# Last stage of a graph network: transposed counts made by casting and transposing transfers in place of TensorE

**Profile.** One profiled execution on the slowest core, in us unless ns is written; L12 is line 12 of the kernel. 1 busy time (PEld: TensorE's weight loads), 2 busy tenths in 40 slices (PEclk: granted clock), 3 DMA queues, 4 the chain that ended last, 5 costly groups with the idle time before them and its releaser, 6 DMA issues. The chain is left out here.

```text
span 3245.8 us, 64970 instructions
## 1 busy us (share of the span) xinstructions
PE 3119.4 (96%) x17606; PEld 2555.3 (79%) x17608; DVE 2231.7 (69%) x5604; ACT 1578.2 (49%) x3180; POOL 1357.3 (42%) x1428
## 2 busy tenths in 40 slices
PE   7799999999999999999998989999999999999899
PEld 6588888888888888888886767777666888888787
DVE  7688888888888888888876989993544333345322
ACT  2366666666666666666664777741111101111444
POOL 2577777777777777777752222210000000000000
PEclk9899999999999999999999999999999999999899
DMA  4555555555555555555546888876545666676454
GB/s 158 163 166 161 162 164 164 163 162 162 164 164 163 164 162 165 164 163 163 164 127 200 254 256 258 265 235 224 165 153 192 223 216 220 229 248 229 142 202 161
DMA packets 298078, 605.52 MB, mean 187 GB/s; under 512 B 43377, under 2 KB 134858, under 8 KB 297994
## 3 DMA queue, kind: packets, MB, share of 16 engines
q1 hardware_dynamic: 198048, 320.90, 31.9%
q0 software_dynamic: 73952, 235.03, 23.8%
q10 hardware_dynamic: 25994, 48.53, 4.1%
HBM read 493.97 MB, written 110.32 MB: 186 GB/s over the span
## 5 line engine op out<-in xcount | busy, mean ns | idle before, releaser
L982 PE MATMUL bank<-parts,ring 128*128 128x512 f32 x2500 | 636.8, 404 | 4.0 <-ACT bank L1267 2.1
L982 PEld LDWEIGHTS bank<-parts,ring 128*128 128x128 f32 x2500 | 461.5, 189 | 112.6 <-issue 16.1
L624 POOL DMA_INDIRECT msgs<-rows_out,sidx x416 | 411.0, 988 | 152.1 <-issue 95.4
L617 POOL DMA_INDIRECT p_in<-p_tab,gidx x416 | 400.3, 962 | 139.8 <-issue 98.7
L617 POOL DMA_INDIRECT q_in<-q_tab,gidx x416 | 400.0, 961 | 126.7 <-issue 124.9
L679 PE MATMUL bank<-hidden1h,w1h 128*108 128x512 f32 x936 | 407.4, 435 | 2.0 <-DVE hidden2l L867 2.0
L679 PE MATMUL bank<-w2h,hidden2h 108*128 108x256 f32 x1248 | 404.0, 324 | 0.0
L680 PE MATMUL bank<-hidden1l,w1h 128*108 128x512 f32 x936 | 369.2, 394 | 0.0
L681 PE MATMUL bank<-hidden1h,w1l 128*108 128x512 f32 x936 | 368.0, 393 | 0.0
L1124 PE MATMUL bank<-at_dst,at_src 128*128 128x320 f32 x1088 | 324.6, 380 | 36.9 <-DVE at_src L1096 29.8
L786 ACT ACTIVATE hidden2h<-bank,b1c 108x512 fp32r<-108x512 f32 (+1 forms) x312 | 214.5, 688 | 297.6 <-PE bank L695 297.6
(11 more groups left out here) (258 smaller groups left out, 6114.7 us busy)
## 6 DMA issues: line engine op xcount, KB each, us to landing
ring<-counts SPq DMA_DIRECT2D x500, 320.0 KB, 3.6
R_buf<-msgs SPq DMA_DIRECT2D x544, 130.0 KB, 3.0
counts<-cells ACTq DMA_DIRECT2D x125, 320.0 KB, 3.2
eT<-in_edge_T SPq DMA_DIRECT2D x104, 256.0 KB, 3.0
ring<-counts SPq DMA_DIRECT2D x25, 960.0 KB, 6.5
ring<-counts SPq DMA_DIRECT2D x25, 640.0 KB, 4.5
p_in<-p_tab,gidx POOLq DMA_INDIRECT x416, 3.2
q_in<-q_tab,gidx POOLq DMA_INDIRECT x416, 3.2
```

The source lines that it names most:

```text
L617: pool.indirect_dma_start(out=rows_in[:, z, c], out_offset=None, in_=tab[:], in_offset=bass.IndirectOffsetOnAxis(ap=gidx[:, z, which, c:c ...
L624: pool.indirect_dma_start(out=msgs[:], in_=rows_out[:, z, c], in_offset=None, out_offset=bass.IndirectOffsetOnAxis(ap=sidx[:, z, c:c + 1], ...
L982: mm = pe.matmul(psum[i].rearrange("p (w c) -> p w c", w=2), ring[:, m % SLOTS, i * P:(i + 1) * P].bitcast(dt), parts[sides(k)[0]][:, :, a ...
```

**Old kernel.**

| | us |
|---|---|
| median of 3 runs (lowest, highest) | 3245.65 (3242.16, 3247.39) |
| profiled execution, its own time | 3247.51 |
| its span in the trace | 3245.8 |
| PE busy in it | 3119.4 (96%) |
| last sums of layer 3 end at | 2995.4 |
| products of the last stage start at | 3027.5 |

**Reference program.**

```python
x = _layernorm(x + _L0_gnn_ref(x, edge_attr_128, src, dst, ...))
x = _layernorm(x + _L1_gnn_ref(x, edge_index, ...))
x = _layernorm(x + _L2_gnn_ref(x, edge_index, ...))
x = _layernorm(x + _L3_gnn_ref(x, edge_index, L3_gnn_W, L3_gnn_b))

def _L3_gnn_ref(x, edge_index, W, b):
    row, col = edge_index[0], edge_index[1]
    h = x @ W + b
    agg = segment_sum(h[col], row, num_segments=n)
    return agg * inv_deg[:, None]
```

**Modification.**

`EXACT` falls from 2048 to 256: up to that count two-byte floats are exact, and above it the other branch, in float32, runs as a spare path. A DRAM tensor `counts_b` (25 x 128 x 3200, two bytes) is added. In each layer POOL issues casting transfers from `counts` to it, one node tile each (`narrow`), seven in layers 0 to 2 and four in layer 3, each held until a number of sums is done and the one before has landed. After its last count load SP issues 25 transposing transfers, one at a time, into two buffers in `R_buf`. ACT widens them to float32 in four buffers (`widened`, which also waits until the products four tiles before are done), and `turn` is gone from this branch. `products` cycles through four banks, and four source tiles stand in `P_LAST` and `A_LAST` among the last node steps. DVE writes normalized tiles to `own` itself, so the copies `o` go. The loops of the last stage are written out.

```diff
-EXACT = 2048
+EXACT = 256
+        counts_b = nc.dram_tensor("counts_b", [T, P, NP], BF16)
...
-            P_LAST = ("00 01 02 03 tr0 04 pr0 05 06 tr1 10 pr1 11 tr2 12 pr2 13 tr3 14 pr3 15 tr4 16 pr4").split()
-            A_LAST = ("00 01 02 03 s0 o0 x0 04 s1 y0 o1 05 06 x1 s2 10 y1 o2 11 x2 s3 12 y2 o3 13 x3 s4 14 y3 o4 15 "
-                      "x4 16 y4").split()
+            P_LAST = ("00 01 02 03 04 10 11 tr0 12 pr0 13 14 tr1 20 pr1 21 22 23 tr2 24 pr2 30 31 tr3 32 pr3 33 34 tr4 "
+                      "pr4 05 06 15 16 25 26 35 36").split()
+            A_LAST = ("00 01 02 03 04 05 06 10 s0 11 x0 12 13 s1 y0 14 15 16 20 x1 21 22 s2 y1 23 x2 24 s3 y2 25 26 30 31 "
+                      "x3 32 s4 y3 33 34 x4 35 36 y4").split()
...
+                    for n in range(T):
+                        z = n % 2
+                        if n < 2:
+                            sp.wait_ge(S["ev"], 3 * T + (NP + D - 1) // D)
+                            slot_free(sp, 4 * B * T - SLOTS + TURNED[z] - TB)
+                        else:
+                            sp.wait_ge(S["gh"], T + QN * (n - 1))
+                        sp.wait_ge(S["cast"], 16 * T)
+                        if n > 0:
+                            sp.wait_ge(s_A[TURNED[1 - z]], 16 * (uses(TURNED[1 - z]) + (n - 1) // 2 + 1))
+                        sp.dma_start_transpose(turned_b[z], counts_b[n]).then_inc(s_A[TURNED[z]], 16)
...
+                    def narrow(a, tiles):
+                        pool.wait_ge(S["g"], tiles)
+                        wait(pool, S["cast"], 16 * a)
+                        pool.dma_start(counts_b[a].rearrange("p (b c) -> p b c", b=B), rows_v[:, a]
+                                       ).then_inc(S["cast"], 16)
...
+                        for j in range(7 if k < 3 else 4):
+                            narrow(7 * k + j, k * T + 3 * j + 4)
...
+                        if q == 0:
+                            pe.wait_ge(S["ev"], SUMS - TB + z + 1 if n < 4 else SUMS + n - 3)
+                        if n == 0 and q == QN - 2:
+                            pe.wait_ge(S["vt"], SUMS)
+                        pe.wait_ge(S["gh"], T + QN * n + q + 1)
...
+                    def widened(n, q):
+                        z = n % 2
+                        act.wait_ge(s_A[TURNED[z]], 16 * (uses(TURNED[z]) + n // 2 + 1))
+                        act.wait_ge(S["g"], SUMS + max(n - 3, 0))
+                        at_q = slice(4 * q, tiles_of(q).stop)
+                        act.copy(AT_exact[n % 4][:, at_q].bitcast(F32R), turned_b[z][:, at_q]).then_inc(S["gh"], 1)
...
-                        v.tensor_scalar(tile[:, i], tmp, mv[:, i, 0:1], rstd[:, i:i + 1],
+                        v.tensor_scalar(own[:, t], tmp, mv[:, i, 0:1], rstd[:, i:i + 1],
```

More of the change, by code:

```diff
@@ L1372, in build, with tiles_of @@
             f_o = [sem(f"f_o{i}") for i in range(2)]
[L1373 to L1377, removed]
-            QN = (T + 3) // 4
[L1380 to L1388, removed]
+            bU = psum[0:4]
+            AT_exact = [parts[1][:, w].rearrange("p a c -> p (a c)")[:, x * NP:(x + 1) * NP]
+                        .rearrange("p (s n) -> p s n", s=T) for w in range(2) for x in range(2)]
+            AT_full = 4 * [R_buf[:, NP:2 * NP].rearrange("p (s n) -> p s n", s=T)]
+            QN = (T + 3) // 4
+            def tiles_of(q):
+                return range(4 * q, min(4 * q + 4, T))
             with nc.Block() as block:
@@ L1498, in products, with turn @@
                             mm.then_inc(S["g"], 1)
[L1500 to L1504, removed]
[L1505 to L1532 removed]
+                    def turn(n, q):
+                        if q == 0:
+                            pe.wait_ge(s_A[0], 16 * (uses(0) + n + 1))
+                        wait(pe, S["gh"], T + QN * n + q)
+                        for s in tiles_of(q):
+                            mm = pe.transpose(psum[5][:, (s - 4 * q) * P:(s - 4 * q + 1) * P], row[:, s * P:(s + 1) * P],
+                                              ident[:])
+                        mm.then_inc(S["gt"], 1)
                     turned = {}
@@ L1636, in _ @@
                             if s.isdigit():
-                                turned_out(int(s[0]), int(s[0]), int(s[1]), AT_exact, F32R)
+                                widened(int(s[0]), int(s[1]))
                             else:
                                 step(3, B - 1, s[0], int(s[1]))
-                        last_stage(AT_exact, F32R, True)
+                        for n in range(4, T):
+                            for q in range(QN):
+                                widened(n, q)
+                            root(n - 4)
+                            store(n - 4)
+                        for n in range(T - 4, T):
+                            root(n)
+                            store(n)
                     with act.Else():
                         tiles(3, B - 1)
-                        last_stage(AT_full, F32, False)
+                        for n in range(T):
+                            wait(act, S["gt"], T + QN * n)
+                            act.dma_start(row.rearrange("p (b c) -> p b c", b=B), rows_v[:, n]).then_inc(s_A[0], 16)
+                            for q in range(QN):
+                                turned_out(n, q)
+                            root(n)
+                            store(n)
                     act.wait_ge(f_o[0], 16 * (T // 2 + 1))
@@ L1655, in summed @@
                         v.wait_ge(S["g"], n + 1)
[L1656 removed]
+                        wait(v, S["gt"] if n < T + TB else S["tr"], n - TB + 1)
                         wait(v, S["ev"], n)
```

161 lines of the change are left out of this document (48 added, 113 removed).

**After the run.** Change in run time: -2.6%.

| | before | after |
|---|---|---|
| median, us (lowest, highest; runs) | 3246.52 (3242.16, 3247.56; 4) | 3162.41 (3157.70, 3163.48; 4) |
| span of the profiled execution, us | 3245.8 | 3161.2 |
| last sums of layer 3 end at | 2995.4 | 2982.4 |
| last product of the last stage ends at | 3239.7 | 3153.4 |

The changed kernel takes 0.9741 of the time, 95% interval 0.9724 to 0.9757: 84.1 us less, where 71.4 were forecast. The table shows at once that the difference from the forecast isn't in the last stage alone: 13.0 us are gone before it begins.

A forecast was written before the change was run, and what follows sets the result against it. PE was taken as the bound, its turns as avoidable work. Seam ending at 3040, 21 tiles at 6.11 (128.3 us) and 6.1 at the end gave span 3174.4, 71.4 less: 3174 us, own range 3155 to 3200 (0.58).

The forecast's parts named there:

- Copies `o`: ACT's 50 copies of 0.4 us, said to hide beside sums; removal gives only a slightly shorter chain at the seam.
- Turns: Steady last stage: without PE's turns each tile costs 6.11 us instead of 8.59, 2.48 us less.
- Seam: Layer 3 to last stage: node tiles 7 us apart, fifth `tr` at 3031, left-over sets end at 3040.
- Rival C: Seam: PE's short waits keep the clock at 0.50, +20 us, 3194; counted into the forecast's own range.
- End: From the last product to the end of the span: stays 6.1 us, as before.
- The sum: Whole span: 3174.4 us, 71.4 less than before; median 3174 us.
- What must hide: ACT: Last stage: widening 0.618 us, ACT 5.3 us of a tile's 6.11; at 0.812 ACT would bound, 8 us more.
- Transposing transfers: Last stage: each lands in 5.6 us, hidden under 6.11; range 4.9 to 13.4 us.
- rival A: Last stage: transposing transfers become the bound, slower beyond t = 10.2 us; chance 0.12 for t 7.1 to 10.2, 0.11 beyond.
- Casts: Layers: 25 casts at 4.5 to 6.8 us of all engines fit in 272 us free; costed at nothing.
- rival B: Layers: casts take engines from count loads, saving gone at c = 13.7 us per cast; chance mild 0.08, in earnest 0.07.
- D: Branch not taken (a count over 256, so float32 runs) or the seam swallows the gain; no separate chance given.

The follow-up runs named there:

- e1_own_only: Kernel before, with only DVE writing normalized tiles to `own` itself and ACT's 50 copies gone: 3233.20 us, ratio 0.9957.
- e2_copies_back: Changed kernel with the 25 copies of layer 0 put back on ACT, with DVE's waits for them: 3177.69 us, ratio 0.9791.
- e8_order: Changed kernel with only the order of PE's and ACT's steps at the seam altered, first `tr` two sets earlier: 3149.63 us, ratio 0.9702.
- e3_no_overlap: Changed kernel with all products and widenings of the last stage behind the last node steps: 3166.35 us, ratio 0.9755.
- e4_turn_twice: Changed kernel with every transposing transfer done twice in series to the same place: 3276.33 us, ratio 1.0089.
- e5_plain_load: Changed kernel with a plain load of the same bytes in place of each transposing transfer, counts not turned: 3158.29 us, ratio 0.9730.
- e11_two_in_flight: e10_roots with a transposing transfer waiting only for its buffer, so two can be under way: 3146.65 us, ratio 0.9689.
- e10_roots: e8_order with ACT's root and store of a tile after the widening three tiles later, not four: 3149.29 us, ratio 0.9698.
- e6_cast_twice: Changed kernel with every casting transfer done twice in series to the same place: 3163.65 us, ratio 0.9745.

**Why the prediction was right or wrong.**

**Copies `o`: the step that failed.** "The copies `o` (50 of 0.4 us on ACT) hid beside sums, so they give nothing but a slightly shorter chain at the seam." They gave 12 to 13 us in layer 0. e1_own_only and e2_copies_back show it from both sides: a layer 0 12.0 us shorter than before with nothing else of the change, and one of 257.5 us instead of 244.5 with the copies back. The shorter chain at the seam came too, with 2.0 us in e1_own_only. In layer 0 PE's linear step waits for ACT's `T_buf`, so ACT is on the path there, and a copy in the order between `s` and `g`, with a wait for DVE ahead of it, is paid for. The share of ACT (41.3 of 250 us in the earlier trace rows) told of an engine with time to spare; PE's waits by line, which were not read for the layers, told of the order. ACT spends 10.1 us of layer 0 on the copies and waits 13.7 us for DVE ahead of them; how much of the loss is the copies' own time, and how much these waits and those of DVE that go with the copies, was not tried apart. The step's other half, sums that end near 2995, fell with it.

**Turns.** They are gone, as said. The 6.11 us for a tile was mis-sized: it is the length of a group of 25 that stands alone, the end of its last matmul included. In a stretch a tile takes 25 x 0.233 = 5.83, so the turns had cost 2.76 and not 2.48. The Trainium skill (TensorE: Matmul & The Clock Gate, Step-by-step: what each phase is for) says that the drain of one matmul overlaps the fill of the next; by that rule a single group counts the last drain and a stretch doesn't, and the trace agrees in direction, with 6.11 - 5.83 = 0.28 us more for the group that stands alone.

**Seam.** With 13.0 us off for layer 0, the forecast was 3018 for the fifth `tr`, 3022 for the last sets and 3027 for their end; measured 3019.4, 3023.1 and 3030.9. The pitch of 7 us was about right in size (7.4) and wrong in its cause: I put it down to the amount of work on ACT, and e8_order does the same work at 4.9 and 4.0. Rival C, the clock, was part of it, with half clock from 3011 to 3019 and at the last sets; idle time and clock together came to 3.9 us over the forecast, not to 20. So the overlap was worth 4 us as written (3166.35 - 3162.41, e3_no_overlap) and 17 in a better order (3166.35 - 3149.63).

**End.** 6.1 us was forecast and 7.8 measured: DVE takes up the last tile 0.6 us after PE's last product, since the norms behind the last widening follow at 2.88 us each. From the issue of the last store to the end of the span it is 4.2 us instead of 3.0; what fills the other 1.2 was not tried and stays open.

**The sum.** 3174.4 - 13.0 (layer 0) + 3.9 (seam) - 5.8 (21 tiles to 3153.4, 122.5 us instead of 128.3) + 1.7 (end) = 3161.2, the span measured. So the whole difference from the forecast is layer 0's; that the other three misses come to nothing together is luck.

**What must hide: ACT.** 0.618 us taken and 0.616 measured for a widening. In steady running PE waits for none.

**Transposing transfers.** 5.6 us taken, 5.4 measured; rival A didn't come. Its mechanism was real: e4_turn_twice shows the pace go over to the transfers, and e8_order shows the chain on them once PE begins its last sets 13 us earlier. The upper end, 54 ns for each piece of 256 bytes, was too dear: 0.679 x 16 x 100 / 54944 = 20 ns. The 54 ns are a store's packet, and that carries 3.07 MB / 3120 = 984 bytes. The Trainium skill (DMA: Bandwidth & Descriptors, Specifications) gives 512 bytes as the least for full rate; e5_plain_load agrees in direction, for the same bytes hold the engines 4.0 us in pieces and 2.5 in runs, though there the turning is gone as well as the pieces. The Trainium skill (same page, Latency and other measured facts) states 261 GB/s for a transposing transfer, 3.1 us by my estimate; that is more than was seen here, where 0.82 MB in 4.0 us of engine time is 205 GB/s.

**Casts.** 4.5 to 6.8 us of all engines taken, nothing for the path; the queue of POOL's transfers had 12.6% of 1061 us in the changed kernel, at most 5.35 us for each of 25, and nothing on the path. The cover was there: twice the casts still fit, with 2.3 us of waits for the ring. Three times the casts, some 15 us of all engines for a tile (42.8% of 880 us for 75 casts), are slower than the kernel before, as rival B has it beyond c = 13.7, but in another way than B said: by the order on POOL's queue and not by late count loads. **D**: the short branch was taken; all 150 widenings are there.

**What to carry to other kernels.**

An engine with a low busy share can still be on the path stage by stage: before a removed step is costed at nothing, look up who waits for that engine in that stage. A list that overlaps two chains by hand should be read for a circle, where a small step of one engine waits behind work that the other can't take yet; here the order alone was worth 12.8 us. And a pace is read from a stretch, with its ends taken off, not from one group that stands alone.

**What was unexpected of the hardware.**

- A transposing transfer of 800 KB went in some 3232 packets (54944 for 17), 20 ns each on an engine, 2.7 times cheaper than the packets of the stores (54 ns), from which I had its upper end; those carry 984 bytes, these 254.
- Two transposing transfers under way on one queue moved no more than one at a time, 17 in 100 us. They raised the queue's share to 0.85 (e11_two_in_flight) from 0.71 (e10_roots), landed in 7.0 us instead of 5.4, and still left the chain of waits.
- DMA engines busy at 0.98 (e6_cast_twice, 2650 to 2900 us) with casts and count loads side by side cost PE 2.3 us of waits in all.
- After 5.9 us of idle PE the clock was at 0.50 for the whole of the node steps that follow (e3_no_overlap, 2985 to 3000 us, PE busy for 8.6 of 15), and a node tile still took only 3.9 us.
